# Moving the attention scores one unit later, and their mask from TensorE to ScalarE, in a two-stage transformer kernel

## The chip, the core and the metric

The kernel runs on one core of one Trainium2 chip. Each core has five engines with queues of their own, which run in order and wait for each other through semaphores: TensorE (PE in the profile; its weight loads are PEld), VectorE (DVE), ScalarE (ACT), GpSimd (POOL) and SyncE (SP), which here only issues DMAs. The metric is the device time of one execution in microseconds (us); lower is better.

## What is computed

The input is 8 sequences of 512 tokens with 128 channels. Two blocks follow each other, each with a residual and a layer norm. The first is causal attention with 16 heads. The second, which takes most of the time, is a stack of six layers, each a local attention and a feed-forward:

```
def local_attention(q, k, v):          # windows of 32 queries; keys of the same and the last window
    sim = jnp.einsum('bhwie,bhwje->bhwij', bq, bk2) * QK_SCALE
    sim = jnp.where(mask, -jnp.finfo(sim.dtype).max, sim)
    attn = jax.nn.softmax(sim, -1)
    out = jnp.einsum('bhwij,bhwje->bhwie', attn, bv2)
def attn_layer(x, Wqkv, qs, ksc, Wo):
    q, k, v = jnp.split(x @ Wqkv, 3, -1)          # 16 heads of 64
    q = l2norm(q) * qs ; k = l2norm(k) * ksc      # then rotary tables with scales
    ...
    return out @ Wo
def ffn_layer(x, g, bln, W1, b1, W2, b2):
    ...
    a, gate = jnp.split(xn @ W1 + b1, 2, -1)      # xn is the layer norm of x
    return a * jax.nn.gelu(gate, approximate=False) @ W2 + b2
for i in range(6):
    x = attn_layer(shift_tokens(x), ...) + x
    x = ffn_layer(shift_tokens(x), ...) + x
```

All of it is in float32.

## The kernel before

The stack runs as 48 iterations (6 layers by 8 sequences) of 8 units each, 384 units in all. A unit is 128 tokens by 8 heads. The five engines each have an instruction stream written out by hand, unit after unit, as a function `step(n)`; the order in that function is the order in which the engine works. Step n does different stages of different units: with m = n-1, m2 = n-2, m3 = n-3 it projects unit n, turns (transposes) the normed q and k of unit m, and does softmax and values of unit m2. The feed-forward of the iteration before is fed into the same steps: `ff(n, spot)` issues its pieces at three or four spots in a step. I call the units of an iteration u0 to u7. In u0 to u3 and u7 TensorE has three feed-forward matmuls in its step, in u6 two, in u4 two (one of them small), in u5 one.

Per step, by engine, in order:

- TensorE: project q and k of unit n (L1071), turn the attention output `on` of m3 (L893 on), project v of n (L1085), spot 0, turn k and then q of m (L893 qkr), turn the probabilities `pr` of m2 (L893 pr), spot 1, write the mask of m into the score bank `SB_` by a matmul with the identity (L1112), add the scores of m to it (L1120), multiply the probabilities of m2 with v (L1132, "values" below), spot 2.
- ScalarE: exponential of m2 (L518; in u7 later, behind the third gelu), two copies out of the projection of n, plain (`raw`, L531) and squared (L534), copy `oT` of m3 (L541), two copies of the turned k (`kT`, L553), one of the turned q (`qT`, L556), one of the turned probabilities (`pT`, L561), v (L567). Gelus (L575) at the end of u6 and in u7; they and the exponential need different function tables.
- VectorE: sum of the probabilities (L734, L737), sum of squares (`ss`, L750), two rotary steps (L754, L766), maximum and subtraction of the scores (L774, L778), division of the output (L786), the norm of q and k (`qkr`, L793), and feed-forward pieces between them; L819 and L820 add the attention's output to the stream at the head of u4, L851 and L853 that of the feed-forward at the head of u2.
- GpSimd: rotary product with the sine (L403), clamp (L411), power -0.5 (`rn`, L414). The norm of q and k on VectorE waits for the latter.

Which units pass from stage to stage is guarded by counting semaphores, for instance `pt_copied` (the copy `pT` is there) ahead of the values, and `qt_copied`, `kt_copied` ahead of the scores.

Of the kernel before, what the change touches and what calls it, by code (L numbers as in the profile page):

```python
# [30 lines left out]
P = 128  # L31
# [95 lines left out]
def build(nc, x, wq1_d, wk1_d, wv1_d, wqkv_d, qs_d, ks_d, wo_d, lng_d, lnb_d, w1_d, b1_d, w2_d, b2_d,  # L127
          rot_d, masks_d, ident_d, parts_d, out):
    with ExitStack() as ctx:
# [115 lines left out]
        kt_done, qt_done, kt_copied, qt_copied = sem("kt_done"), sem("qt_done"), sem("kt_copied"), sem("qt_copied")  # L245
        s_done, max_done, sub_done, exp_done = sem("s_done"), sem("max_done"), sem("sub_done"), sem("exp_done")
# [186 lines left out]
        def _(act):  # L433
# [80 lines left out]
            def exponential(m2):  # L514
                act.wait_ge(sub_done, m2 + 1)
                need(act, pt_done, m2)
                need(act, sum_done, m2)
                nc.scalar.activation(pr[:], sm[:], ACT.Exp).then_inc(exp_done, 1)  # L518

            def step(n):  # L520
                l, b, it, u, hf, j = unit_of(n)
                m, m2, m3 = n - 1, n - 2, n - 3
                late = u == 7 and n >= 2 * UNITS - 1
# [12 lines left out]
                if 0 <= m3 < N:  # L536
# [5 lines left out]
                                         SB_.rearrange("p (h t) -> p h t", t=P), ACT.Copy).then_inc(ot_copied, 1)  # L542
                ff(n, 0)
                if 0 <= m2 < N and late:
                    exponential(m2)
# [22 lines left out]
                ff(n, 2)  # L568
# [37 lines left out]
        def _(dve):  # L606
# [132 lines left out]
            def step(n):  # L739
                l, b, it, u, hf, j = unit_of(n)  # L740
                m, m2 = n - 1, n - 2
                late = u == 7 and n >= 2 * UNITS - 1
                ff(n, 0)
                if 0 <= m2 < N and not late:
                    sums(m2)
                if n < N:
# [3 lines left out]
                    nc.vector.tensor_reduce(ss[:], sq, AX.X, ALU.add).then_inc(red_done, 1)  # L750
                    dve.wait_ge(raw_done, n + 1)
# [9 lines left out]
                ff(n, 1)  # L761
# [9 lines left out]
                if 0 <= m < N:  # L771

                    dve.wait_ge(s_done, m + 1)
                    nc.vector.tensor_reduce(mx[:], SB_.rearrange("p (h k) -> p h k", k=2 * WIN), AX.X,  # L774
                                            ALU.max).then_inc(max_done, 1)
                    dve.wait_ge(max_done, m + 1)
                    need(dve, exp_done, m)
                    nc.vector.tensor_tensor(sm[:], SB_.rearrange("p (h k) -> p h k", k=2 * WIN),  # L778
                                            mx[:].unsqueeze(2).broadcast_to([P, HH, 2 * WIN]),
                                            ALU.subtract).then_inc(sub_done, 1)  # L780
# [14 lines left out]
                ff(n, 3)  # L795
# [9 lines left out]
            def ff(n, spot):  # L805

                for f, v in feeds(n):
# [29 lines left out]
                    if (v, spot) == (6, 0):  # L837
# [4 lines left out]
                                                       op0=ALU.mult, op1=ALU.mult).then_inc(xn_done, 1)  # L842
                    if (v, spot) == (7, 2):
                        gated(f, 0, F1)
                    if (v, spot) == (8, 0):
                        gated(f, 1, FB)
                    if (v, spot) == (8, 2):
# [43 lines left out]
        def _(pe):  # L891
# [164 lines left out]
            def step(n):  # L1056
                l, b, it, u, hf, j = unit_of(n)
                m, m2, m3 = n - 1, n - 2, n - 3
                if n < N:
# [13 lines left out]
                    last.then_inc(proj_done, 1)  # L1073
                if 0 <= m3 < N:

                    pe.wait_ge(o_done, m3 + 1)
                    need(pe, sub_done, min(n - 1, N))
                    for h in range(HP):
                        last = turn(SB_[:, h * P:(h + 1) * P], on[:, 2 * h:2 * h + 2, :].rearrange("p h d -> p (h d)"))
# [7 lines left out]
                ff(n, 0)  # L1087
                if 0 <= m < N:
# [6 lines left out]
                    pe.wait_ge(raw_done, min(n + 1, N))  # L1095
                    pe.wait_ge(sq_done, min(n + 1, N))
                    for h in range(HP):
                        last = turn(QK[:, 1, h * P:(h + 1) * P], qkr[:, 2 * h:2 * h + 2, :].rearrange("p h d -> p (h d)"))
                    last.then_inc(qt_done, 1)
                if 0 <= m2 < N:  # L1100

                    pe.wait_ge(exp_done, m2 + 1)
                    for h in range(HP):
                        last = turn(QK[:, 0, h * P:(h + 1) * P], pr[:, 2 * h:2 * h + 2, :].rearrange("p h d -> p (h d)"))
                    last.then_inc(pt_done, 1)
                ff(n, 1)
                if 0 <= m < N:
# [7 lines left out]
                    pe.wait_ge(kt_copied, 2 * m + 2)  # L1115
                    pe.wait_ge(qt_copied, m + 1)
                    for h in range(HP):
                        for w in range(NW):
                            at = mj * P + w * WIN
                            last = nc.tensor.matmul(SB_[32 * w:32 * w + 32, h * P:(h + 1) * P].rearrange("p (r k) -> p r k", r=2),  # L1120
                                                    qT[:, h, 32 * w:32 * w + 32], kT[:, h, :, at:at + 2 * WIN],
                                                    start=False, stop=True, tile_position=(0, 32 * w), skip_group_check=True)
                    last.then_inc(s_done, 1)
                if 0 <= m2 < N:
# [3 lines left out]
                    need(pe, o_done, m2)  # L1128
                    for h in range(HP):
                        for w in range(NW):  # L1130
                            v = vB if w % 2 else vA
                            last = nc.tensor.matmul(OB[32 * w:32 * w + 32, h * P:(h + 1) * P].rearrange("p (r d) -> p r d", r=2), pT[:, h, 32 * w:32 * w + 32],  # L1132
                                                    v[:, 2 * (m2 % NT) + w // 2, :, h],
                                                    start=True, stop=True, tile_position=(0, 32 * w))
                    last.then_inc(pv_done, 1)
                ff(n, 2)

# [19 lines left out]
            def ff(n, spot):  # L1157

                for f, v in feeds(n):
                    l, bb = f // B, f % B  # L1160
                    if (v, spot) == (0, 0):
# [23 lines left out]
                    if v == 3:  # L1185
# [20 lines left out]
                    if (v, spot) == (7, 0):  # L1206
                        pe.wait_ge(gelu_done, f * NF + 1)
                        gate(f, 2, FB)
                    if (v, spot) == (7, 1):
                        pe.wait_ge(gelu_done, f * NF + 2)  # L1210
                        up(f, 0, F1)
                    if (v, spot) == (7, 2):
                        pe.wait_ge(gelu_done, f * NF + 3)
                        up(f, 1, FB)
                    if (v, spot) == (8, 1):
                        pe.wait_ge(h_done, f * NF + 1)
                        up(f, 2, F1)
                    if (v, spot) == (9, 0):
# [3 lines left out]
                        down(f, 0)  # L1222
# [44 lines left out]
```

## Time and profile before

| | us |
|---|---|
| median of 3 runs (lowest to highest) | 4403.42 (4400.56 to 4405.06) |
| the profiled execution's own time | 4403.34 |
| its span, first to last instruction | 4401.5 |
| PE busy in the span | 3960.1 (90%) |
| DVE busy | 3645.0 (83%) |
| ACT busy | 2739.8 (62%) |
| POOL busy | 2834.1 (64%) |

The first attention takes about the first 590 us, the 384 units run from there to about 4310 us, and the last layer norms follow. Busy time of PE is not PE at its peak: matmuls overlap in the records, and a matmul's end is modelled. What can be read well is the start of each group of matmuls, since the next group starts where the one before left the engine. "Slot" below is the time from one group's start to the next one's.

### The profile page before, as it was taken

To read this page: it belongs to the slowest core of one execution; us is meant where nothing else is said; L and a number is where in the kernel's file an instruction comes from. 1 tells how busy PE (TensorE), PEld (TensorE's weight loads), DVE (VectorE), ACT (ScalarE), POOL (GpSimd) and SP (SyncE) were. 2 spreads that over 40 slices of the span, in tenths; PEclk is the share of its full clock that TensorE was granted. 3 is DMA by queue.
4 is the path that set the end of the run, shared out by engine and by line. 5 is a ranking of instruction groups with operands and counts; after the bars stand their busy time and mean duration, and the time that the engine had idled before them with its cause. 6 is when DMAs were issued, how large, how long until landed. Compare 5 with 4: busy or idle time off the path is not lost.

```text
span 4401.5 us, 105367 instructions
## 1 busy us (share of the span) xinstructions
PE 3960.1 (90%) x39307; PEld 2385.4 (54%) x39307; DVE 3645.0 (83%) x4816; ACT 2739.8 (62%) x4410; POOL 2834.1 (64%) x1241
## 2 busy tenths in 40 slices
PE   7888779999999999999999999999999999999995
PEld 3444435555555555555555555555555555555553
DVE  5665668888888888888888888888888888888885
ACT  3444456666666666666666666666666666666663
POOL 1000068777777777777777777777777777777772
PEclk9998989999999999999999999999999999999997
DMA  2000012222222222222222222222222222222221
GB/s 61 6 2 5 0 35 55 55 52 55 69 64 56 53 54 53 74 58 53 55 53 61 69 58 54 53 55 69 65 53 54 55 52 72 58 55 53 52 55 35
DMA packets 282822, 224.97 MB, mean 51 GB/s; under 512 B 68343, under 2 KB 275829, under 8 KB 282357
## 3 DMA queue, kind: packets, MB, share of 16 engines
q1 hardware_dynamic: 282356, 218.70, 19.6%
q8 instruction: 301, 4.93, 0.5%
q14 instruction: 165, 1.34, 0.1%
HBM read 21.33 MB, written 2.10 MB: 5 GB/s over the span
## 4 chain that ended last, share of the span: by engine, by line
issue 54%; POOL 44%; PE 1%; ACT 1%; DVE 0%; POOLq 0%; DVEq 0%; ACTq 0%
POOL heads_qk L403 19%; POOL rn L414 13%; POOL cl L411 10%; POOL frs L396 1%; PE banks L1071 0%; POOLq L124 0%; PE banks L1120 0%; ACT heads_qk L534 0%; PE banks L1132 0%; ACT kT L553 0%; DVE heads_qk L754 0%; POOL tab L387 0%; DVE heads_qk L766 0%; ACT qT L556 0%; PE banks L1192 0%
## 5 line engine op out<-in xcount | busy, mean ns | idle before, releaser
L403 POOL TENSOR_TENSOR heads_qk<-heads_qk,tab 128x1024 f32<-128x1024 f32 x384 | 920.2, 2396 | 746.5 <-ACT heads_qk L531 746.5
L414 POOL TENSOR_TENSOR rn<-cl,neghalf 128x16 f32<-128x16 f32 x384 | 1362.1, 3547 | 32.0
L1071 PE MATMUL banks<-wqkv,stream 128*128 128x512 f32 x1536 | 739.9, 604 | 1.8 <-ACT stream L472 1.3
L518 ACT ACTIVATE pr<-sm 128x512 f32<-128x512 f32 x384 | 241.9, 630 | 717.9 <-DVE sm L778 717.4
L531 ACT ACTIVATE heads_qk<-banks 128x1024 f32<-128x1024 f32 x384 | 392.9, 1023 | 400.6 <-PE banks L1071 395.9
L750 DVE TENSOR_REDUCE ss<-heads_qk 128x16 f32<-128x1024 f32 x384 | 464.1, 1209 | 196.2 <-ACT heads_qk L534 194.9
L793 DVE TENSOR_TENSOR qkr<-heads_qk,rn 128x1024 f32<-128x1024 f32 x384 | 481.9, 1255 | 142.4 <-POOL rn L414 140.6
L553 ACT ACTIVATE kT<-banks 64x512 f32<-64x512 f32 x768 | 454.6, 592 | 153.1 <-PE banks L893 143.6
L754 DVE TENSOR_TENSOR heads_qk<-heads_qk,tab 128x1024 f32<-128x1024 f32 x384 | 537.2, 1399 | 0.0
L1120 PE MATMUL banks<-kT,qT 128*32 128x128 f32 x12288 | 431.8, 282 | 110.7 <-ACT qT L556 93.9
L1120 PEld LDWEIGHTS banks<-kT,qT 128*32 128x32 f32 x12288 | 334.5, 112 | 352.5 <-ACT kT L553 326.8
L411 POOL TENSOR_SCALAR cl<-ss 128x16 f32<-128x16 f32 x384 | 462.5, 1204 | 57.2 <-DVE ss L750 56.6
L893 PEld LDWEIGHTS banks<-ident,qkr 128*128 128x128 f32 x3072 | 358.3, 141 | 256.7 <-issue 214.4
L766 DVE TENSOR_TENSOR heads_qk<-heads_qk 128x1024 f32<-128x1024 f32 x384 | 468.9, 1221 | 10.9 <-POOL heads_qk L403 2.3
L1071 PEld LDWEIGHTS banks<-wqkv,stream 128*128 128x128 f32 x1536 | 280.7, 190 | 320.7 <-issue 319.0
L893 PE MATMUL banks<-ident,qkr 128*128 128x128 f32 x3072 | 409.0, 274 | 38.7 <-DVE qkr L793 19.4
L1132 PE MATMUL banks<-qv,pT 128*32 128x128 f32 x6144 | 417.2, 274 | 0.0
L1147 PE MATMUL banks<-oT,wo 128*128 128x512 f32 x768 | 406.9, 612 | 2.5 <-DVE fh L802 2.5
L1132 PE MATMUL banks<-p_vwin,pT 128*32 128x128 f32 x6144 | 407.4, 274 | 0.0
L1085 PE MATMUL banks<-wqkv,stream 128*128 128x512 f32 x768 | 394.0, 595 | 0.0
L534 ACT ACTIVATE heads_qk<-banks 128x1024 f32<-128x1024 f32 x384 | 391.1, 1019 | 0.0
L487 ACT ACTIVATE p_vwin<-banks 128x256 f32<-128x256 f32 (+3 forms) x512 | 199.8, 439 | 289.7 <-PE banks L963 287.4
(134 smaller groups left out, 7067.7 us busy)
## 6 DMA issues: line engine op xcount, KB each, us to landing
p_vwin<-vn SPq DMA_DIRECT2D x1536, 64.0 KB, 2.1
qv<-vn SPq DMA_DIRECT2D x768, 64.0 KB, 2.1
qv<-vn SPq DMA_DIRECT2D x1344, 32.0 KB, 1.9
wqkv<-in_L_ffn_Wqkv_dram SPq DMA_DIRECT2D x12, 768.0 KB, 5.0
wo<-in_L_ffn_Wo_dram SPq DMA_DIRECT2D x6, 512.0 KB, 4.2
xin<-in_L_attn_x_dram SPq DMA_DIRECT2D x8, 256.0 KB, 2.8
w<-in_L_ffn_W_dram SPq DMA_DIRECT2D x6, 341.0 KB, 3.5
out_dram<-y SPq DMA_DIRECT2D x4, 256.0 KB, 2.3
```

The lines of the kernel that those rows point to most:

```text
L403: pool.tensor_tensor(qs_.rearrange("p (a h) d -> p a h d", a=2), raw.rearrange("p (a h) d -> p a h d", a=2), tab[:, l % 2, 2 * j + 1, :].r ...
L411: pool.tensor_scalar(cl[:], ss[:], 1e-24, None, ALU.max).then_inc(clamp_done, 1)
L414: pool.tensor_tensor(rn[:], cl[:], neghalf[:], ALU.pow).then_inc(rn_done, 1)
L553: nc.scalar.activation(kT[rows, :, r, PAD + mj * P:PAD + (mj + 1) * P], KB[rows, :].rearrange("p (h t) -> p h t", t=P), ACT.Copy).then_inc ...
L750: nc.vector.tensor_reduce(ss[:], sq, AX.X, ALU.add).then_inc(red_done, 1)
L754: nc.vector.tensor_tensor(qc.rearrange("p (a h) d -> p a h d", a=2), raw.rearrange("p (a h) d -> p a h d", a=2), tab[:, l % 2, 2 * j, :].r ...
L766: nc.vector.tensor_tensor(qc.rearrange("p h (t f) -> p h t f", t=2), qc.rearrange("p h (t f) -> p h t f", t=2), qs_.rearrange("p h (t f) - ...
L793: nc.vector.tensor_tensor(qkr[:], qc, rn[:].unsqueeze(2).broadcast_to([P, 2 * HH, D]), ALU.mult).then_inc(norm_done, 1)
L893: return nc.tensor.transpose(dst, src, ident[:])
L1071: last = nc.tensor.matmul(QK[:, i, :], stream[:, batch(b, at, P)], wqkv[:, i * INNER + hf * 512:i * INNER + hf * 512 + 512], start=True, s ...
L1120: last = nc.tensor.matmul(SB_[32 * w:32 * w + 32, h * P:(h + 1) * P].rearrange("p (r k) -> p r k", r=2), qT[:, h, 32 * w:32 * w + 32], kT[ ...
L1132: last = nc.tensor.matmul(OB[32 * w:32 * w + 32, h * P:(h + 1) * P].rearrange("p (r d) -> p r d", r=2), pT[:, h, 32 * w:32 * w + 32], v[:, ...
```

## The change

Four things change in the steps of the units; the rest of the kernel stays.

1. TensorE does the scores of unit m2 right behind the projection of unit n, where it did those of m behind spot 1: they come one step later. The maximum and the subtraction on VectorE move to the head of the step (behind spot 0), the exponential on ScalarE behind the two copies of the projection and the third gelu.
2. The mask matmul is gone but for the very first one. ScalarE writes the mask of the next unit into the score bank by a copy (L560 of the new kernel) behind the copy of the probabilities; the scores are still added to it.
3. The probabilities are turned behind the turns of k and q and behind spot 1; the values follow them directly.
4. Feed-forward pieces change spots, so that spot 1 has a matmul in six of the eight units, and there is a fourth spot on TensorE ahead of the turn of `on`. That turn now goes to the bank of the values.

```diff
--- before.py
+++ after.py
...
@@ ScalarE
...
             def step(n):
...
-                if 0 <= m2 < N and not late:
-                    exponential(m2)
                 if n < N:
...
+                ff(n, 0)
+                if 0 <= m2 < N:
+
+                    act.wait_ge(sub_done, m2 + 1)
+                    need(act, pt_done, m2)
+                    need(act, sum_done, m2)
+                    nc.scalar.activation(pr[:], sm[:], ACT.Exp).then_inc(exp_done, 1)
                 if 0 <= m3 < N:
...
                 if 0 <= m2 < N:
-
-                    act.wait_ge(pt_done, m2 + 1)
-                    need(act, pv_done, m2)
-                    nc.scalar.activation(pT[:].rearrange("p h t -> p (h t)"), QK[:, 0, :], ACT.Copy).then_inc(pt_copied, 1)
+                    probabilities(m2)
                 ff(n, 1)
+                if 0 < m < N:
+
+                    act.wait_ge(sub_done, m)
+                    first = 0 if m % NT else 2 * WIN
+                    nc.scalar.activation(SB_.rearrange("p (h k) -> p h k", k=2 * WIN),
+                                         masks[:, first:first + 2 * WIN].unsqueeze(1).broadcast_to([P, HH, 2 * WIN]),
+                                         ACT.Copy).then_inc(mask_done, 1)
+                ff(n, 2)
...
@@ VectorE
...
                 ff(n, 0)
-                if 0 <= m2 < N and not late:
-                    sums(m2)
+                if 0 <= m2 < N:
+
+                    dve.wait_ge(s_done, m2 + 1)
+                    nc.vector.tensor_reduce(mx[:], SB_.rearrange("p (h k) -> p h k", k=2 * WIN), AX.X,
+                                            ALU.max).then_inc(max_done, 1)
...
                 if n < N:
...
                     nc.vector.tensor_reduce(ss[:], sq, AX.X, ALU.add).then_inc(red_done, 1)
+                if 0 <= m2 < N and not late:
+                    sums(m2)
+                ff(n, 1)
...
@@ TensorE
...
                     last.then_inc(proj_done, 1)
+                if 0 <= m2 < N:
...
+                    need(pe, mask_done, m2)
+                    pe.wait_ge(kt_copied, 2 * m2 + 2)
+                    pe.wait_ge(qt_copied, m2 + 1)
+                    for h in range(HP):
...
+                    last.then_inc(s_done, 1)
+                ff(n, 3)
                 if 0 <= m3 < N:
...
-                    pe.wait_ge(raw_done, min(n + 1, N))
-                    pe.wait_ge(sq_done, min(n + 1, N))
                     for h in range(HP):
                         last = turn(QK[:, 1, h * P:(h + 1) * P], qkr[:, 2 * h:2 * h + 2, :].rearrange("p h d -> p (h d)"))
                     last.then_inc(qt_done, 1)
+                ff(n, 1)
                 if 0 <= m2 < N:
...
+                    turn_probabilities(m2)
 
                     pe.wait_ge(pt_copied, m2 + 1)
...
-                if 0 <= m < N:
-
-                    mj = m % NT
-                    need(pe, ot_copied, m - 1)
-                    mask = maskb[:, 0:2 * WIN] if mj else maskb[:, 2 * WIN:4 * WIN]
-                    nc.tensor.matmul(SB_.rearrange("p (h k) -> p h k", k=2 * WIN), identb[:],
-                                     mask.unsqueeze(1).broadcast_to([P, HH, 2 * WIN]), start=True, stop=False,
-                                     skip_group_check=True)
```

On TensorE, here is unit u1 in an iteration, from the projection of q and k to the first two matmuls of the values (fh,w is the down projection of the feed-forward; x16 counts matmuls as the program has them). Before:

```order
L1071 MATMUL banks<-wqkv,stream 128x512 x2
L893 MATMUL banks<-ident,on 128x128 x4
L1085 MATMUL banks<-wqkv,stream 128x512
L1153 MATMUL banks<-fh,w 128x512 x2
L893 MATMUL banks<-ident,qkr 128x128 x8
L893 MATMUL banks<-ident,pr 128x128 x4
L1153 MATMUL banks<-fh,w 128x512
L1112 MATMUL banks<-maskb,identb 128x512
L1120 MATMUL banks<-kT,qT 32x128 x16
L1132 MATMUL banks<-qv,pT 32x128
L1132 MATMUL banks<-p_vwin,pT 32x128
```

And the same unit in the changed kernel, on TensorE, from the projection to the values:

```order
L1077 MATMUL banks<-wqkv,stream 128x512 x2
L1092 MATMUL banks<-kT,qT 32x128 x16
L899 MATMUL banks<-ident,on 128x128 x4
L1107 MATMUL banks<-wqkv,stream 128x512
L1159 MATMUL banks<-fh,w 128x512
L899 MATMUL banks<-ident,qkr 128x128 x8
L1159 MATMUL banks<-fh,w 128x512
L899 MATMUL banks<-ident,pr 128x128 x4
L1132 MATMUL banks<-qv,pT 32x128
L1132 MATMUL banks<-p_vwin,pT 32x128
```

The scores (kT,qT) have gone from ahead of the values to behind the projection, the mask is gone, and nothing stands between the turn of the probabilities (ident,pr) and the values.

On ScalarE, here is u7, from the copies of the projection to the copy of the probabilities. Before, with the third gelu (fg, 85 rows) and the table load ahead of the exponential:

```order
L531 ACTIVATE heads_qk<-banks 128x1024
L534 ACTIVATE heads_qk<-banks 128x1024
L541 ACTIVATE oT<-banks 128x4x128
L575 ACTIVATE fg<-banks,be 85x512
L518 ACT_TABLE_LOAD
L518 ACTIVATE pr<-sm 128x512
L553 ACTIVATE kT<-banks 64x4x128 x2
L556 ACTIVATE qT<-banks 128x512
L561 ACTIVATE pT<-banks 128x512
```

The same on ScalarE in the changed kernel, up to the mask's copy:

```order
L523 ACTIVATE heads_qk<-banks 128x1024
L526 ACTIVATE heads_qk<-banks 128x1024
L580 ACTIVATE fg<-banks,be 85x512
L534 ACT_TABLE_LOAD
L534 ACTIVATE pr<-sm 128x512
L540 ACTIVATE oT<-banks 128x4x128
L549 ACTIVATE kT<-banks 64x4x128 x2
L552 ACTIVATE qT<-banks 128x512
L573 ACTIVATE pT<-banks 128x512
L560 ACTIVATE banks<-masks 128x512
```

The exponential stands ahead of `oT` here, and the mask's copy is new; in the other units the order is the same without gelu and table load.

On VectorE, here is the border between u1 and u2 in the changed kernel, from the norm of q and k of u1 to the sum of squares of u2:

```order
L800 TENSOR_TENSOR qkr<-heads_qk,rn 128x1024
L857 SCALAR_TENSOR_TENSOR stream<-banks,b,stream 64x512
L859 SCALAR_TENSOR_TENSOR stream<-banks,b,stream 64x512
L752 TENSOR_REDUCE mx<-banks 128x8
L756 TENSOR_TENSOR sm<-banks,mx 128x512
L763 TENSOR_REDUCE ss<-heads_qk 128x16
```

Before, the sum of the probabilities (`lsum`) stood behind the two additions to the stream, and maximum and subtraction came near the end of the step; now the maximum, the subtraction and the sum of squares stand right behind these additions.

## Rows read from the trace of the kernel before

**Rows 1.** Chain that ended last: start, length in us, what (three of its pieces).

```profile
1046.08 5.55 issue
...
1122.79 5.55 issue
...
2136.01 7.04 issue
```

**Rows 2.** Timeline of TensorE, unit u2: start, busy us, engine, line, operation.

```profile
2080.43 1.98 PE L1071 MATMUL banks<-wqkv,stream 128*128 128x512 f32 x4
2082.25 0.60 PE L893 MATMUL banks<-ident,on 128*128 128x128 f32 x4
...
2083.54 1.02 PE L1147 MATMUL banks<-oT,wo 128*128 128x512 f32 x2
2084.40 1.04 PE L893 MATMUL banks<-ident,qkr 128*128 128x128 f32 x8
2085.28 0.60 PE L893 MATMUL banks<-ident,pr 128*128 128x128 f32 x4
2085.71 1.02 PE L1147 MATMUL banks<-oT,wo 128*128 128x512 f32 x2
2086.57 0.38 PE L1112 MATMUL banks<-maskb,identb 128*128 128x512 bf16 x1
2087.02 1.08 PE L1120 MATMUL banks<-kT,qT 128*32 128x128 f32 x32
2087.89 0.27 PE L1132 MATMUL banks<-qv,pT 128*32 128x128 f32 x1
...
2089.86 1.88 PE L1071 MATMUL banks<-wqkv,stream 128*128 128x512 f32 x4
```

**Rows 3.** Timeline of ScalarE, the same unit.

```profile
2082.45 1.02 ACT L531 ACTIVATE heads_qk<-banks 128x1024 f32<-128x1024 f32 x1 [0.69 <-PE banks L1071]
...
2085.04 1.21 ACT L553 ACTIVATE kT<-banks 64x512 f32<-64x512 f32 x2 [0.16 <-PE banks L893]
2086.28 0.60 ACT L556 ACTIVATE qT<-banks 128x512 f32<-128x512 f32 x1
2086.77 0.59 ACT L561 ACTIVATE pT<-banks 128x512 f32<-128x512 f32 x1
```

**Rows 4.** Timelines of TensorE, VectorE and ScalarE, from u1's values to the exponential.

```profile
2079.41 0.27 PE L1132 MATMUL banks<-qv,pT 128*32 128x128 f32 x1
...
2079.68 0.69 DVE L774 TENSOR_REDUCE mx<-banks 128x8 f32<-128x512 f32 x1 [0.76 <-PE banks L1120]
2080.40 0.69 DVE L778 TENSOR_TENSOR sm<-banks,mx 128x512 f32<-128x512 f32 x1
...
2081.13 0.63 ACT L518 ACTIVATE pr<-sm 128x512 f32<-128x512 f32 x1 [1.75 <-DVE sm L778]
```

**Rows 5.** Timelines of ScalarE and TensorE, u7 of the same iteration.

```profile
2131.24 0.69 ACT L575 ACTIVATE fg<-banks,be 85x512 f32<-85x512 f32 x1
2131.95 1.28 ACT L518 ACT_TABLE_LOAD   x1
...
2133.93 0.70 PE L893 MATMUL banks<-ident,pr 128*128 128x128 f32 x4 [1.99 <-ACT pr L518]
```

**Rows 6.** Windows around such a wait: PE, PEld, DVE, ACT, POOL busy, granted clock, DMA.

```profile
1275.00:1277.00 2.00, 2.00 (x5) 0.52 (x3) 1.18 (x3) 1.78 (x4) 1.94 (x1) 0.50 0.04 8
```

**Rows 7.** Timeline of TensorE, u4.

```profile
2106.59 1.08 PE L1120 MATMUL banks<-kT,qT 128*32 128x128 f32 x32 [0.92 <-ACT qT L556]
```

**Rows 8.** Timelines of VectorE and GpSimd, head of u2.

```profile
2082.88 0.73 DVE L851 SCALAR_TENSOR_TENSOR stream<-banks,b,stream 64x512 f32<-64x512 f32 x1
...
2084.44 0.69 DVE L734 TENSOR_REDUCE lsum<-pr 128x8 f32<-128x512 f32 x1
...
2085.28 1.18 DVE L750 TENSOR_REDUCE ss<-heads_qk 128x16 f32<-128x1024 f32 x1
...
2087.78 3.86 POOL L414 TENSOR_TENSOR rn<-cl,neghalf 128x16 f32<-128x16 f32 x1
```

More of the change, by code:

```diff
@@ L245, in build @@
         kt_done, qt_done, kt_copied, qt_copied = sem("kt_done"), sem("qt_done"), sem("kt_copied"), sem("qt_copied")
+        mask_done = sem("mask_done")
         s_done, max_done, sub_done, exp_done = sem("s_done"), sem("max_done"), sem("sub_done"), sem("exp_done")
@@ L512, in _ @@
             act.wait_ge(params_in, 16 * DEPTH * (3 + 2 * NF))
[L514 to L518, printed above, removed]
             def step(n):
@@ L541, in step @@
                     nc.scalar.activation(oT[:, hf3 * HP:(hf3 + 1) * HP, j3 * P:(j3 + 1) * P],
[L542 to L545, printed above, removed]
+                                         OB.rearrange("p (h t) -> p h t", t=P), ACT.Copy).then_inc(ot_copied, 1)
                 if 0 <= m < N:
@@ L567, in step, with probabilities @@
                     nc.scalar.activation(vn[:, n % 3].rearrange("p r h d -> p (r h d)"), VB, ACT.Copy).then_inc(v_copied, 1)
-                ff(n, 2)
+            def probabilities(m2):
+                act.wait_ge(pt_done, m2 + 1)
+                need(act, pv_done, m2)
+                nc.scalar.activation(pT[:].rearrange("p h t -> p (h t)"), QK[:, 0, :], ACT.Copy).then_inc(pt_copied, 1)
             def gelu(f, c, bank):
@@ L1073, in step @@
                     last.then_inc(proj_done, 1)
+                if 0 <= m2 < N:
+                    if m2 == 0:
+                        nc.tensor.matmul(SB_.rearrange("p (h k) -> p h k", k=2 * WIN), identb[:],
+                                         maskb[:, 2 * WIN:4 * WIN].unsqueeze(1).broadcast_to([P, HH, 2 * WIN]),
+                                         start=True, stop=False, skip_group_check=True)
+                    need(pe, mask_done, m2)
+                    pe.wait_ge(kt_copied, 2 * m2 + 2)
+                    pe.wait_ge(qt_copied, m2 + 1)
+                    for h in range(HP):
+                        for w in range(NW):
+                            key = m2 % NT * P + w * WIN
+                            last = nc.tensor.matmul(SB_[32 * w:32 * w + 32, h * P:(h + 1) * P].rearrange("p (r k) -> p r k", r=2),
+                                                    qT[:, h, 32 * w:32 * w + 32], kT[:, h, :, key:key + 2 * WIN],
+                                                    start=False, stop=True, tile_position=(0, 32 * w), skip_group_check=True)
+                    last.then_inc(s_done, 1)
+                ff(n, 3)
                 if 0 <= m3 < N:
                     pe.wait_ge(o_done, m3 + 1)
-                    need(pe, sub_done, min(n - 1, N))
                     for h in range(HP):
-                        last = turn(SB_[:, h * P:(h + 1) * P], on[:, 2 * h:2 * h + 2, :].rearrange("p h d -> p (h d)"))
+                        last = turn(OB[:, h * P:(h + 1) * P], on[:, 2 * h:2 * h + 2, :].rearrange("p h d -> p (h d)"))
                     last.then_inc(ot_done, 1)
@@ L1099, in step @@
                     last.then_inc(qt_done, 1)
+                ff(n, 1)
                 if 0 <= m2 < N:
[L1102 to L1107, printed above, removed]
-                    mj = m % NT
-                    need(pe, ot_copied, m - 1)
-                    mask = maskb[:, 0:2 * WIN] if mj else maskb[:, 2 * WIN:4 * WIN]
-                    nc.tensor.matmul(SB_.rearrange("p (h k) -> p h k", k=2 * WIN), identb[:],
-                                     mask.unsqueeze(1).broadcast_to([P, HH, 2 * WIN]), start=True, stop=False,
-                                     skip_group_check=True)
[L1115 to L1124, printed above, removed]
+                    turn_probabilities(m2)
                     pe.wait_ge(pt_copied, m2 + 1)
                     pe.wait_ge(vwin_in[m2 % 2], landed(m2))
-                    need(pe, o_done, m2)
+                    need(pe, ot_copied, m2)
                     for h in range(HP):
@@ L1136, in step, with turn_probabilities @@
                 ff(n, 2)
+            def turn_probabilities(m2):
+                pe.wait_ge(exp_done, m2 + 1)
+                for h in range(HP):
+                    last = turn(QK[:, 0, h * P:(h + 1) * P], pr[:, 2 * h:2 * h + 2, :].rearrange("p h d -> p (h d)"))
+                last.then_inc(pt_done, 1)
             def gate(f, c, bank):
@@ L1160, in ff @@
                     l, bb = f // B, f % B
-                    if (v, spot) == (0, 0):
+                    if (v, spot) == (0, 1):
                         need(pe, h_done, f * NF - 1)
@@ L1184, in ff @@
                         out(f, 4)
-                    if v == 3:
+                    if v == 3 and spot < 3:
                         out(f, 5 + spot)
@@ L1222, in ff @@
                         down(f, 0)
+                    if (v, spot) == (9, 1):
                         down(f, 1)
-                    if (v, spot) == (9, 1):
+                    if (v, spot) == (9, 2):
                         down(f, 2)
```

39 lines of the change are left out of this document (18 added, 21 removed).

## The prediction

> **What bounds the kernel now.** I read the chain that ended last first. It is cut into thousands of pieces, but it repeats: one piece of 5.55 or about 7 us recurs in every iteration of eight units, and from one to the next, at the same place, an iteration takes 1122.79 - 1046.08 = 76.71 us [rows 1]. The pieces of 7.02 to 7.04 us (24 in the chain) are the same piece 1.48 us longer; more of them below. So the kernel is 48 times such an iteration, and what a unit takes decides.
>
> Then the timeline of TensorE over one unit [rows 2]. The slots follow each other with no hole: projection of q and k 1.82, `on` and v together 1.29, feed-forward 0.86, turns of k and q 0.88, of the probabilities 0.43, feed-forward 0.86, mask 0.45, scores 0.87, and 1.97 for the values and one more feed-forward; in all 9.43. The values alone take 1.02 (from 2079.41 in [rows 4] to 2080.43 in [rows 2]), which leaves 0.95 for the feed-forward behind them: leaving the small matmuls costs 0.10 over 0.86 (the projection behind them has it too: 1.72 without it).
>
> It looks as if TensorE were the bound by its own work, and the mask's 0.45 to be had. The timeline of ScalarE beside it says otherwise [rows 3]. The turns of k and q start at 2084.40; kT is copied 0.64 later, qT 1.24 after that, and the scores start 0.74 after qT's start, 2.62 behind the turns. The work laid between (0.88 + 0.43 + 0.86 + 0.45 = 2.62) fills this exactly, the mask among it. In u4, which has no feed-forward at spot 1, the same chain shows as a wait of 0.92 for qT [rows 7]. So the path through a unit is: projection, `on`, v, feed-forward, turns of k and q, **copies by ScalarE**, scores, values, feed-forward. The copy pT (0.49 behind qT) ends under the scores' 0.87 and costs nothing.
>
> The third place is u7. ScalarE does the gelu, loads a table (1.28) and only then the exponential, and TensorE waits 1.99 us for it [rows 5]. After such a wait the granted clock is sometimes 0.50, that is 1.2 in place of 2.4 GHz, for two more us and longer [rows 6]; these are the 24 longer pieces, 1.48 us each.
>
> **The change, part by part.** I put the end of the projection at 0 and count with the slots above.
>
> *A regular unit (u1, u3).* Scores 0.87, leaving them 0.10 (taken from the values' exit), `on` and v 1.29, feed-forward 0.86: the turns of k and q start at 3.12. Then k, q, feed-forward, probabilities: 0.88 + 0.86 + 0.43, so TensorE is through 2.17 later. ScalarE meanwhile does kT at +0.64, qT at +1.88 and pT at +2.37; the turned probabilities are there at 2.17 plus the lag of 0.20 that kT has too [rows 2, 3], so both are ready at the same time. The values start 0.74 after pT's start, as the scores did after qT's: +3.11. **TensorE stands 0.94 us, with nothing in the queue ahead of the values.** Before, mask and scores lay there. The unit takes 1.72 + 3.12 + 3.11 + 1.02 + 0.95 = 9.92, where the same sum for before gives 9.33 (9.43 less the exit). The mask is saved, but it lay inside the wait for qT; the path gains the copy pT (0.49) and an exit.
>
> Is the exponential in time? The maximum starts 0.27 behind the end of the scores, the subtraction 0.72 after it, the exponential 0.73 after that [rows 4]: at 1.14, 1.86, 2.59. `oT` follows about 0.5 later and kT another 0.5, at 3.6, just ahead of 3.12 + 0.64 = 3.76. It costs nothing here. VectorE must be free at 1.14: the sum of squares now starts at 2.47, `rn` ends 6.36 after such a start [rows 8], at 8.83, and qkr (1.1) at 10.0, which is 0.1 into the next unit. Free.
>
> *u0* comes behind u7's values with no feed-forward between: 10.02. *u2:* VectorE's two additions to the stream take 1.56 [rows 8] and start at 0.1, so the maximum starts at 1.64 and not at 1.14; kT goes from 3.76 to 4.1: 10.28. *u4:* two such additions at the same place, 0.3 late: 10.22. Without a feed-forward at spot 1 the wait ahead of the values is 3.11 + 0.3 - 1.31 = 2.1. *u5:* no spot 0 either; kT waits for the exponential and `oT` and starts at 3.6, values at 3.6 + 2.47 = 6.06, wait 2.5; unit 9.8. *u6:* no feed-forward behind the values: 8.97. *u7:* gelus and mask of u6 make ScalarE about 0.3 late for the first copy; squares end, gelu at 2.35, exponential 2.00 later (gelu 0.71, table 1.28, [rows 5]), `oT`, kT at 5.35, values at 7.82: 1.82 + 7.82 + 1.02 = 10.66. The wait for the exponential is gone (it ends at 5.0, the probabilities' turn comes at 5.7), in its place stand 1.7 for pT.
>
> Sum: 10.02 + 9.92 + 10.28 + 9.92 + 10.22 + 9.8 + 8.97 + 10.66 = 79.79, against 76.71: **+3.08 per iteration, +148 us for 48.**
>
> *The clock.* The 24 losses at u7 go with the wait there: -24 x 1.48 = -36. Waits of 2.1 in u4 and 2.5 in u5 come; 1.99 at u7 lost the clock in 24 of 47 iterations, 0.92 in u4 in none (no longer piece there). The nearest row is u7's, so I take 24 losses in each of the two: +71. Bounds: none, and all 96 (+142).
>
> *The rest.* The mask on ScalarE is one more copy like pT (0.49 apart) behind the chain, in an engine that is idle over a third of the time; it is done more than 3 us before the scores that need it, so `mask_done` is not waited for; if it were, TensorE would stand right behind the projection. v's copy comes half a us later and is needed two units on. The DMAs that spread v are issued by SyncE as before. The bank that the turn of `on` goes to now is free, since `oT` is copied well ahead of the values. The waits for `raw` and the squares ahead of k bind only in u5, under its other wait. Entry into the scores behind a wide matmul is not shown: 0 at least, and at most what the mask's slot has beyond half of a feed-forward's 0.86 passes, 0.45 - 0.21 = 0.24. Since the scores started exactly when qT allowed, I take 0. The Trainium skill ("TensorE: Matmul & The Clock Gate", Part 3, The mechanism) says that a weight load runs under matmuls in flight only where the row groups differ or the background buffer is free; all 128 rows are in use on both sides here, which speaks for something over 0, at most 0.24 x 8 x 48 = 92 us by this bound, 4678 in all.
>
> The profiled execution took 4403.3 (span 4401.5), 0.1 from the median. 4403.3 + 148 - 36 + 71 = **4586**.
>
> **Rivals.**
> - *The clock holds* (0.22): no losses in u4 and u5. For it: waits under 1 us never cost any, and only half of those at u7 did. 4403.3 + 148 - 36 = 4515.
> - *More is lost* (0.13): the entry costs up to 0.24, or u4 and u5 lose the clock nearly always: 4640 to 4740.
> - *Faster* (0.12): the values do not wait for pT, as ScalarE's copies come earlier than the chain of [rows 3] lets them. Without the waits of 0.94 in five units, 0.36 more in u2, and 2.1, 2.5 and 1.7, the iteration loses 11.3 us; u4 to u6 would then be held at about 8.7 by GpSimd (sine from 1.3 on, `rn` up to 8.83), which gives back 2.7. 79.8 - 8.6 = 71.2, less 36 us of clock: about 4103. It needs more than a third of the 11.3 us covered to pass the present time. Against it: kT, qT and pT need the one engine in that order, and the lag is a row.
> - *About the same* (0.08): waits partly covered, 4395 to 4470. 0.03 of it lies within 0.2% (9 us), about what a measurement can tell from no change.
> - The forecast has 0.45.
>
> The range: no clock loss and no exit cost (0.10 x 8 x 48 = 38 off 4515) give 4477, losses in every u4 and u5 with half of the entry 4657 + 46 = 4703. With the upper half of the partly covered cases it is 4440 to 4700, which leaves out the faster 0.12, 0.04 below and 0.04 above. Slower 0.85, same 0.03, faster 0.12.
>
> **What the changed profile would show.** Right: the values' group waiting for pT about 0.9 us in u0 to u3 and u6, 2 and more in u4 and u5; units of 9.9 us with u7 near 10.7; no wait for the exponential; no wait for `mask_done`; granted clock at half behind u4 and u5. Wrong: a wait at the scores, VectorE late for the maximum in every unit, or values that start at once behind the turned probabilities.

## The result, and the profile after

The change makes the kernel slower:

| | before | after |
|---|---|---|
| median of 4 runs (lowest to highest), us | 4402.51 (4400.56 to 4405.06) | 4578.94 (4574.62 to 4580.24) |
| ratio to before, 95% interval | | 1.0412 [1.0392, 1.0431] |
| profiled execution / its span, us | 4403.34 / 4401.5 | 4577.91 / 4576.1 |

The page's first part for the changed kernel, busy time, share of the span and instructions of each engine:

```profile
PE 3988.9 (87%) x38924; PEld 2319.5 (51%) x38924; DVE 3565.1 (78%) x4816; ACT 2927.7 (64%) x4793; POOL 2228.8 (49%) x1241
```

PE's share falls from 90% to 87%, and ACT gains 188 us, 0.49 for each of the mask's 383 copies. No engine is full: of the 174.6 us that the span is longer PE is busy for 28.8, and the rest it waits. What is waited for stands in the chain that ended last. This is its piece over one iteration without a loss of clock, its first projection, then one regular unit (u1), and the projection behind the last unit (start, length, what):

```profile
742.40 1.91 PE banks L1077 x4
...
752.62 1.72 PE banks L1077 x4
754.34 1.01 PE banks L1092 x32
755.35 0.59 PE banks L899 x4
755.93 0.86 PE banks L1107 x2
756.80 0.86 PE banks L1159 x2
757.65 0.45 PE banks L899 x4
...
758.13 0.46 ACT kT L549
...
758.74 0.59 ACT kT L549
...
759.36 0.60 ACT qT L552
759.96 0.51 ACT pT L573
...
760.51 1.08 PE banks L1132 x32
...
762.65 1.72 PE banks L1077 x4
...
822.06 1.91 PE banks L1077 x4
```

Read it from the top: projection, scores, `on`, v, a feed-forward, the first half of the turns, then four copies by ScalarE in a row (kT in two halves, qT, pT), the values, a feed-forward, and the next projection 10.03 us after the last. In [rows 1] the chain of before went along GpSimd and showed only the period; here it lies on the path itself. The iteration takes 822.06 - 742.40 = 79.66, where it took 76.71.

TensorE's timeline shows where that leaves holes: the first two groups of u1 and its end, then the values of u4, u5 and u7, and last those of u5 in the next iteration; for both of u5 also what follows them (the bracket is the idle time before, and what ended it).

```profile
2298.78 1.88 PE L1077 MATMUL banks<-wqkv,stream 128*128 128x512 f32 x4
2300.59 1.08 PE L1092 MATMUL banks<-kT,qT 128*32 128x128 f32 x32
...
2303.82 1.04 PE L899 MATMUL banks<-ident,qkr 128*128 128x128 f32 x8
...
2305.55 0.60 PE L899 MATMUL banks<-ident,pr 128*128 128x128 f32 x4
2306.84 0.30 PE L1132 MATMUL banks<-qv,pT 128*32 128x128 f32 x1 [0.69 <-ACT pT L573]
...
2336.91 0.30 PE L1132 MATMUL banks<-qv,pT 128*32 128x128 f32 x1 [1.53 <-ACT pT L573]
...
2346.70 0.30 PE L1132 MATMUL banks<-qv,pT 128*32 128x128 f32 x1 [2.03 <-ACT pT L573]
...
2347.71 1.12 PE L1206 MATMUL banks<-fdg,ones 128*128 128x512 f32 x2
2348.67 1.88 PE L1077 MATMUL banks<-wqkv,stream 128*128 128x512 f32 x4
...
2367.30 0.30 PE L1132 MATMUL banks<-qv,pT 128*32 128x128 f32 x1 [1.23 <-ACT pT L573]
...
2426.37 0.30 PE L1132 MATMUL banks<-qv,pT 128*32 128x128 f32 x1 [2.03 <-ACT pT L573]
...
2427.74 2.08 PE L1206 MATMUL banks<-fdg,ones 128*128 128x512 f32 x2
2429.61 2.25 PE L1077 MATMUL banks<-wqkv,stream 128*128 128x512 f32 x4
```

[rows 2] had no hole, and the one wait of [rows 5] was for the exponential. Now every unit waits for pT. From the turn's start (2305.55) to the values' (2306.84) are 1.29 us, of which the turn's own slot takes 0.43; 0.86 is empty. In all, these waits are the largest of TensorE's (engine, line, what; us in total, times, longest):

```profile
PE banks L1132 <- ACT pT L573: 402.6, 384, 2.0
```

ScalarE in the same u1 shows the queue:

```profile
2304.45 1.21 ACT L549 ACTIVATE kT<-banks 64x512 f32<-64x512 f32 x2
2305.69 0.60 ACT L552 ACTIVATE qT<-banks 128x512 f32<-128x512 f32 x1
2306.19 0.60 ACT L573 ACTIVATE pT<-banks 128x512 f32<-128x512 f32 x1
```

kT starts 0.63 behind the turn of k, qT 1.24 later, pT 0.50 later, and the values 0.65 behind pT's start. Against [rows 3] one copy has been added ahead of what TensorE waits for.

Two us from 0.6 behind the start of u5's values, without a loss and with one (busy PE, PEld, DVE, ACT, POOL, granted clock, DMA):

```profile
2347.30:2349.30 2.00, 2.00 (x24) 1.08 (x13) 2.00 (x3) 0.35 (x1) 0.48 (x1) 1.00 0.06 16
2427.00:2429.00 2.00, 2.00 (x20) 1.10 (x11) 2.00 (x3) 0.32 (x1) 0.44 (x1) 0.50 0.09 24
```

After the same wait of 2.03 us the second stretch ran at half the clock, 1.2 in place of 2.4 GHz: the two small matmuls of L1206 take 1.87 to the projection's start, and 0.96 where the clock held (2347.71 to 2348.67). In the 47 iterations behind the first, u5 takes 11.39 to 11.70 us in 31, 10.61 in four in which the clock had fallen in u4 already, and 9.75 in the other 12. u4 takes 10.05 and is longer in 7, u7 in none.

### The profile page after: what moved, and what is told of

It is laid out like the page before. It is cut to its first block, busy times and chain, and to the rows that moved or that the text cites. A ratio compares the mean times of both kernels' runs of the same rounds, so it can differ in the third digit from the quotient of the medians.

```text
span 4576.1 us, 104611 instructions
## 1 busy us (share of the span) xinstructions
PE 3988.9 (87%) x38924; PEld 2319.5 (51%) x38924; DVE 3565.1 (78%) x4816; ACT 2927.7 (64%) x4793; POOL 2228.8 (49%) x1241
## 4 chain that ended last, share of the span: by engine, by line
PE 52%; ACT 24%; issue 19%; DVE 2%; POOL 1%; SPq 1%; DMA 0%; ACTq 0%; POOLq 0%; DVEq 0%
PE banks L1077 14%; ACT kT L549 9%; PE banks L1132 8%; PE banks L1092 7%; PE banks L899 6%; PE banks L1107 5%; PE banks L1153 5%; ACT qT L552 4%; ACT pT L573 4%; PE banks L1159 2%; ACT fg L580 2%; PE banks L1206 2%; ACT L580 1%; ACT L534 1%; PE banks L1202 1%
## 5 line engine op out<-in xcount | busy, mean ns | idle before, releaser
L404 POOL TENSOR_TENSOR heads_qk<-heads_qk,tab 128x1024 f32<-128x1024 f32 x384 | 906.4, 2360 | 1490.5 <-ACT heads_qk L523 1490.5
L415 POOL TENSOR_TENSOR rn<-cl,neghalf 128x16 f32<-128x16 f32 x384 | 1127.1, 2935 | 32.1 <-POOL cl L412 0.2
L1077 PE MATMUL banks<-wqkv,stream 128*128 128x512 f32 x1536 | 784.5, 635 | 2.9 <-ACT stream L473 1.3
L1132 PE MATMUL banks<-qv,pT 128*32 128x128 f32 x6144 | 418.4, 278 | 402.6 <-ACT pT L573 402.6
L752 DVE TENSOR_REDUCE mx<-banks 128x8 f32<-128x512 f32 x384 | 265.6, 692 | 559.3 <-PE banks L1092 559.3
L1132 PEld LDWEIGHTS banks<-qv,pT 128*32 128x32 f32 x6144 | 312.2, 110 | 493.6 <-ACT pT L573 493.6
L1077 PEld LDWEIGHTS banks<-wqkv,stream 128*128 128x128 f32 x1536 | 301.3, 204 | 360.8 <-issue 359.1
L772 DVE TENSOR_TENSOR heads_qk<-heads_qk,tab 128x1024 f32<-128x1024 f32 x384 | 466.6, 1215 | 0.5 <-issue 0.5
L1092 PEld LDWEIGHTS banks<-kT,qT 128*32 128x32 f32 x12288 | 315.2, 110 | 299.5 <-issue 299.0
L1092 PE MATMUL banks<-kT,qT 128*32 128x128 f32 x12288 | 419.4, 278 | 0.0
L1132 PE MATMUL banks<-p_vwin,pT 128*32 128x128 f32 x6144 | 418.5, 278 | 0.0
L1107 PE MATMUL banks<-wqkv,stream 128*128 128x512 f32 x768 | 394.1, 595 | 0.0
```

The lines of the kernel that those rows point to most:

```text
L404: pool.tensor_tensor(qs_.rearrange("p (a h) d -> p a h d", a=2), raw.rearrange("p (a h) d -> p a h d", a=2), tab[:, l % 2, 2 * j + 1, :].r ...
L415: pool.tensor_tensor(rn[:], cl[:], neghalf[:], ALU.pow).then_inc(rn_done, 1)
L772: nc.vector.tensor_tensor(qc.rearrange("p (a h) d -> p a h d", a=2), raw.rearrange("p (a h) d -> p a h d", a=2), tab[:, l % 2, 2 * j, :].r ...
L1077: last = nc.tensor.matmul(QK[:, i, :], stream[:, batch(b, at, P)], wqkv[:, i * INNER + hf * 512:i * INNER + hf * 512 + 512], start=True, s ...
L1107: nc.tensor.matmul(VB.rearrange("p (r h d) -> p r h d", r=2, d=D), stream[:, batch(b, at, P)], wv, start=True, stop=True).then_inc(v_done, 1)
```

## The experiments

Theory A in the expectations is the prediction's: the values wait for pT, which ScalarE copies behind kT and qT. All kernels but one are variants of the changed one.

**The turn earlier on TensorE.** It moves only the turn of the probabilities ahead of the feed-forward at spot 1.

```diff
-                ff(n, 1)
                 if 0 <= m2 < N:
                     turn_probabilities(m2)
+                ff(n, 1)
+                if 0 <= m2 < N:
                     pe.wait_ge(pt_copied, m2 + 1)
```

> The changed kernel with the probabilities turned ahead of spot 1, so that a feed-forward matmul stands between the turn and the values; ScalarE's order stays. Theory A (ScalarE's chain kT, qT, pT sets when the values start, wherever the turn stands): no change, 4579 within 15 us, the values still start 3.02 us behind the turns of k and q in u0 to u3. Theory B (the turn itself comes too late behind the feed-forward matmul): 0.85 less in six units, 0.85 x 6 x 48 = 245 us faster, about 4335.

4576.65 us (one run), every unit, where it has no loss of clock, within 0.05 of the changed kernel's. TensorE:

```profile
2212.44 1.04 PE L899 MATMUL banks<-ident,qkr 128*128 128x128 f32 x8
2213.32 0.60 PE L899 MATMUL banks<-ident,pr 128*128 128x128 f32 x4
...
2215.45 0.30 PE L1133 MATMUL banks<-qv,pT 128*32 128x128 f32 x1 [0.68 <-ACT pT L573]
```

The probabilities are turned 0.88 behind k and not 1.73, and the values still start 3.01 behind the turn of k. With ScalarE's order as it is, when they are turned does not matter; when ScalarE reaches them does.

**The copy earlier on ScalarE.** pT ahead of kT and qT; TensorE as in the changed kernel.

```diff
+                if 0 <= m2 < N:
+                    probabilities(m2)
                 if 0 <= m < N:
...
                     nc.scalar.activation(qT[:].rearrange("p h t -> p (h t)"), QK[:, 1, :], ACT.Copy).then_inc(qt_copied, 1)
-                if 0 <= m2 < N:
-                    probabilities(m2)
```

> The changed kernel with ScalarE's copy pT ahead of kT and qT (these are needed only one step later); TensorE's order stays. Theory A: u0 to u3 and u6 stay at their length, since the turn ends just when qT's copy did; u4 gains 0.86, u5 1.4, u7 0.5, 2.8 x 48 = 134 us, and the clock losses of u4 and u5 (69 us) go with their waits: about 4376. Theory B (the turn is late): no change in any unit, 4579.

4596.6 us (one run). u0 to u3 are unchanged at 10.05, as A has it, since pT now waits for a turn that TensorE issues behind its feed-forward. The total missed by some 220 us: I had counted the gains in u4, u5 and u7 and overlooked who else waits behind pT, and in u4 the clock, which was to hold, fell in 40 of 47 iterations (some 64 us in u4 and u5). The waits name the first:

```profile
PE banks L1077 <- ACT qT L554: 85.3, 101, 1.2
...
PE banks L1202 <- ACT fsq L587: 55.7, 48, 1.5
```

The projection writes the bank out of which qT is copied, and where no feed-forward lies between values and projection it waits 0.84. In u4 the copy `fsq`, which the layer norm's mean (L1202) needs, stands behind kT and qT and is 1.15 late. So this run alone does not price the copy's place.

**Both.** The two edits above together.

> Both edits of the two runs before: the turn ahead of spot 1 and pT copied first. Theory A: the wait ahead of the values goes in u0 to u3 and u6 (0.85 each), u4 gains 0.86, u5 1.4, u7 1.3, together 7.8 x 48 = 375 us, and 69 us of clock losses: about 4135, faster than before the change (4403). Theory B: the same as the first run, about 4335. Theory C (the changed kernel is slow because ScalarE has the mask and an exponential ahead of its copies): both stay, so hardly faster than 4579.

4387.53 us (10 runs), ratio 0.9973 [0.9963, 0.9984]. In a regular unit the wait for pT is gone:

```profile
2312.64 0.30 PE L1133 MATMUL banks<-qv,pT 128*32 128x128 f32 x1
...
2324.04 1.05 PE L1203 MATMUL banks<-mean_w,fsq 128*128 128x1 f32 x8 [1.15 <-ACT fsq L587]
...
2342.58 1.95 PE L1077 MATMUL banks<-wqkv,stream 128*128 128x512 f32 x4 [0.73 <-ACT qT L554]
```

u0 to u3 take 9.27, 0.76 less each. In these units neither edit alone gave anything: the turn on TensorE and the copy on ScalarE were ready at the same time, and both had to move. The total was expected near 4135, some 252 us less. The same two waits as above (the last two rows) are 131 of these, 75.4 and 55.7; a wait for the exponential in u7 is 32; and the clock still fell in u4, in 24 of 47 iterations, some 38. The rest is not broken down here.

**u4 too.** There the turn of the probabilities goes ahead of that of k and q, as no feed-forward covers it.

```diff
+                if 0 <= m2 < N and u == 4:
+                    turn_probabilities(m2)
                 if 0 <= m < N:
...
-                if 0 <= m2 < N:
+                if 0 <= m2 < N and u != 4:
                     turn_probabilities(m2)
```

> The run before, with the probabilities of u4 turned ahead of k and q, since u4 has nothing at spot 1. Theory A: u4 loses another 0.8 us, 38 us in all, about 4095; theories B and C expect no difference to the run before.

4324.28 us (4 runs), ratio 0.9837 [0.982, 0.9854]. u4 falls from 10.42 without a loss to 9.73, and it loses the clock in 7 iterations instead of 24. The total of 4095 missed as before: u6 and u7, at 10.38 and 9.75, did not move.

**The copies sorted by who waits.** On top of the last, q is turned and copied ahead of k, and spot 1 of ScalarE (`fsq` in u4) stands ahead of both. This beats both kernels if the two waits are all that is left.

```diff
+                ff(n, 1)
                 if 0 <= m < N:
...
-                    act.wait_ge(kt_done, m + 1)
+                    act.wait_ge(qt_done, m + 1)
                     need(act, s_done, m)
+                    nc.scalar.activation(qT[:].rearrange("p h t -> p (h t)"), QK[:, 1, :], ACT.Copy).then_inc(qt_copied, 1)
+                    act.wait_ge(kt_done, m + 1)
```

> The fastest version so far (turn ahead of spot 1, pT first, u4's turn ahead of k and q) with two waits taken away that its trace shows and that I had not counted: in u4 the feed-forward's variance waits for the square fsq, which stands behind kT and qT now, so fsq goes right behind pT; in u6 and u7 the next projection waits 0.73 us for the copy qT, so q is turned and copied ahead of k. Theory A with these two waits: u4 from 9.73 to about 8.7, u7 from 9.75 to about 9.0, u6 stays as ScalarE is busy with gelus there; 1.75 x 48 = 84 us less than that version's 4324: about 4240. If they were not what held u4 and u7: 4315 to 4330.

4213.42 us (4 runs, 4210.87 to 4219.17), ratio 0.9581 [0.9565, 0.9597], an iteration 73.42. Its units are 9.27 four times, then 8.71, 8.41, 10.23 and 8.98; but for u2 at the five borders between layers, the clock lengthens none of them. TensorE in u4 has no hole left:

```profile
2621.74 0.30 PE L1135 MATMUL banks<-qv,pT 128*32 128x128 f32 x1
2622.84 1.05 PE L1205 MATMUL banks<-mean_w,fsq 128*128 128x1 f32 x8
```

and of the 402.6 us of waits for pT, 36.4 remain, as in the run before; the largest of its waits is now that for the exponential:

```profile
PE banks L899 <- ACT pr L534: 62.2, 50, 1.3
...
PE banks L1135 <- ACT pT L573: 36.4, 53, 0.7
```

**The mask back on TensorE, in the changed kernel.** ScalarE's copy is out, and the mask's matmul stands ahead of the scores.

```diff
-                if 0 < m < N:
...
-                                         ACT.Copy).then_inc(mask_done, 1)
...
-                    need(pe, mask_done, m2)
+                    need(pe, sub_done, m2)
+                    first = 0 if m2 % NT else 2 * WIN
+                    nc.tensor.matmul(SB_.rearrange("p (h k) -> p h k", k=2 * WIN), identb[:],
```

> The changed kernel with the mask written by TensorE again, right ahead of the scores; ScalarE's mask copy is gone. Theory A: behind the projection the mask matmul lies on the path, 0.2 to 0.36 us in every unit (its slot of 0.45 before, less the entry into the scores), 80 to 140 us slower, 4660 to 4720. Theory C (ScalarE's mask copy is what slows the units): faster than 4579, by up to 0.5 x 8 x 48 = 190 us.

4650.1 us (one run), 10 below what A expected at least. u0 to u4 take 10.24 to 10.27, 0.22 more. TensorE:

```profile
2247.95 1.88 PE L1070 MATMUL banks<-wqkv,stream 128*128 128x512 f32 x4
2249.66 0.38 PE L1077 MATMUL banks<-maskb,identb 128*128 128x512 bf16 x1
2249.97 1.08 PE L1085 MATMUL banks<-kT,qT 128*32 128x128 f32 x32
```

The mask's slot is 0.31 and the projection's 1.71, where the projection that runs into the scores directly takes 1.81 (2298.78 to 2300.59 in the timeline after). So on this path the mask is worth 0.31 - 0.09 = 0.22 a unit: its move to ScalarE did save time here, and is not what made the kernel slower.

**The mask alone moved, in the kernel before.** ScalarE writes the mask behind the exponential, `on` is turned in the bank of the values, and the scores stay where they were.

```diff
+                if 0 < m < N:
+                    act.wait_ge(sub_done, m)
...
+                                         ACT.Copy).then_inc(mask_done, 1)
...
-                    need(pe, ot_copied, m - 1)
-                    mask = maskb[:, 0:2 * WIN] if mj else maskb[:, 2 * WIN:4 * WIN]
...
+                    need(pe, mask_done, m)
```

> The kernel before with part 2 of the change alone: ScalarE writes the mask (behind the exponential), and the turn of the attention output goes to the bank of the values; everything else stays as it was before. Theory A (the mask lay inside the wait for qT): the scores still start 2.62 us behind the turns of k and q, no change within 0.3%, 4390 to 4415. Rival D (TensorE was the bound by its own work, and the mask's slot is saved): 0.45 x 8 x 48 = 170 us faster, about 4230.

4388.89 us (10 runs), ratio 0.9984 [0.9968, 1.0001]. All eight units are as long as before to 0.01 us. On TensorE:

```profile
2069.13 1.04 PE L901 MATMUL banks<-ident,qkr 128*128 128x128 f32 x8
...
2071.75 1.08 PE L1127 MATMUL banks<-kT,qT 128*32 128x128 f32 x32 [0.28 <-ACT qT L564]
...
2091.32 1.08 PE L1127 MATMUL banks<-kT,qT 128*32 128x128 f32 x32 [1.14 <-ACT qT L564]
```

The scores start 2.62 behind the turn of k, exactly as in [rows 2]: a wait for qT stands where the mask was, and in u4 it is 1.14 and not 0.92 [rows 7]. An instruction taken out of a stretch whose end another engine sets gives nothing. The interval includes 1, so the median shows no gain; in the profiled executions u7 lost the clock in 15 iterations of 47 here and in 24 before.

**v's matmul twice, in the changed kernel.** In u4 and u5 a second matmul fills part of the hole ahead of the values.

```diff
+                    if u not in (4, 5):
+                        last.then_inc(v_done, 1)
...
+                if n < N and u in (4, 5):
+                    nc.tensor.matmul(VB.rearrange("p (r h d) -> p r h d", r=2, d=D), stream[:, batch(b, at, P)], wv,
+                                     start=True, stop=True).then_inc(v_done, 1)
```

> The changed kernel with the projection of v issued a second time in u4 and u5, at spot 1 behind the turns of k and q, with the same result; 0.86 us of TensorE work inside the waits of 2.1 and 2.5 us. Theory A (the longer u4 and u5 are clock losses after long waits): the units keep their short length of 10.05 and 9.75 nearly always, 50 to 70 us faster, 4510 to 4530, in spite of more work. Rival: the longer ones are due to something else in the units (a DMA or VectorE), no change or slower, 4575 to 4600.

4504.74 us (one run), 74 less with 96 matmuls more. The units are the changed kernel's without losses (10.03 four times, 10.06, 9.75, 9.52, 10.22), and in 46 iterations u4 never takes more than 10.06 and u5 never more than 9.76: neither lost the clock once. TensorE's extra work lies wholly under the wait for ScalarE, of which 0.69 is left in u4 and 1.27 in u5, and the losses are a cost of the hole and not of u4's or u5's work.

## Why the prediction came out as it did

**The path.** The prediction put the values behind kT, qT and pT, 3.11 behind the turn of k; they start 3.02 behind (0.09 sooner: the values follow pT's start by 0.65, not 0.74). Turning earlier alone changed nothing, both together took 0.76 from a regular unit. That part is shown.

**The units.** Predicted and measured, in us (starts of `raw`; the changed kernel without losses):

| | u0 | u1 | u2 | u3 | u4 | u5 | u6 | u7 | sum |
|---|---|---|---|---|---|---|---|---|---|
| predicted | 10.02 | 9.92 | 10.28 | 9.92 | 10.22 | 9.8 | 8.97 | 10.66 | 79.79 |
| measured | 10.03 | 10.03 | 10.03 | 10.03 | 10.05 | 9.75 | 9.52 | 10.22 | 79.66 |

ScalarE is late for `raw` at the head of u7, which shifts the last two: by the projections on TensorE u6 takes 9.07 and u7 10.58. The sum is 0.13 off, but two of its steps missed with opposite signs, and that they nearly cancel is luck.

*The entry into the scores*, taken as 0 with a bound of 0.24, is 0.09: behind a feed-forward the projection's slot is 1.81 ahead of the scores, where it was 1.72 ahead of the turn of `on` before (1.71 ahead of the mask in the run with the mask back). With exits of the scores and of `on` and v 0.04 and 0.06 longer than I took and the values 0.09 sooner, a regular unit gets 0.11 more than predicted. By the reordering rule of the Trainium skill ("TensorE: Matmul & The Clock Gate", Part 3, The mechanism), weight loads are pulled ahead only where row groups or weight buffer allow it; the measured 0.09 speaks for something in this direction, and at 0.09 x 384 = 35 us it is well under the bound of 92.

*VectorE's lateness* in u2 (0.36) and u4 (0.3) did not come. The step that failed is `rn` ending 6.36 behind the sum of squares [rows 8]. VectorE's timeline in u1 of the changed kernel, with the second addition and the maximum of u2, and GpSimd's beside it:

```profile
2303.08 1.21 DVE L763 TENSOR_REDUCE ss<-heads_qk 128x16 f32<-128x1024 f32 x1
2304.20 0.68 DVE L739 TENSOR_REDUCE lsum<-pr 128x8 f32<-128x512 f32 x1
...
2310.49 0.76 DVE L859 SCALAR_TENSOR_TENSOR stream<-banks,b,stream 64x512 f32<-64x512 f32 x1
2311.77 0.69 DVE L752 TENSOR_REDUCE mx<-banks 128x8 f32<-128x512 f32 x1 [0.52 <-PE banks L1092]
```

```profile
2304.37 0.25 POOL L412 TENSOR_SCALAR cl<-ss 128x16 f32<-128x16 f32 x1 [0.21 <-DVE ss L763]
2304.71 2.93 POOL L415 TENSOR_TENSOR rn<-cl,neghalf 128x16 f32<-128x16 f32 x1
```

`rn` ends at 2307.64, 4.56 behind the sum's start; the norm is done sooner, the additions end at 2311.25, and the maximum waits for the scores, not for VectorE. I had added up durations of instructions that were slow because of what ran beside them (the last section shows it); the change moved the reduction `lsum` to that place.

**The waits.** Empty ahead of the values: 0.86 in a regular unit (0.94 predicted; the bracket says 0.69, since it counts from the modelled end of the turn), and by the brackets 1.53 in u4 (2.1; of the 0.57 between them 0.3 is the lateness that did not come, 0.09 the sooner values and 0.17 the bracket's way of counting), 2.03 in u5 (2.5), 1.23 in u7 (1.7). There is no wait for `mask_done` and none for the exponential in u7, as predicted.

**The clock.** 36 us were to go with the wait in u7, and did: it has no loss. 24 losses of 1.48 were to come in each of u4 and u5, 71 us. Measured over 47 iterations are 13.4 us in u4 and 55.9 in u5, 69 in all: the sum was right and its parts were not, 7 losses at a wait of 1.53 (1.40 to 3.17 us each, with what they take from u5) and 31 at 2.03 (1.64 to 1.95). That the two errors cancel is luck. That they are losses behind the waits and not something else, the second matmul for v shows: with the holes cut short 74 us go.

Together: 4403.3 + 48 x 2.95 - 36 + 69 = 4578, against 4577.91 for the profiled execution and 4586 on record.

**The rivals.** *The clock holds* (4515) is what the run with v twice measured, 4504.74, but not what the change did. *More is lost* (4640 to 4740) needed the entry at its bound or nearly every u4 and u5; they were 0.09, and 38 of 94. *Faster*, 4103, needed the values not to wait for pT. In the version with sorted copies they hardly wait any more, and it takes 4213.42; it needs another order on two engines.

## What to carry to other kernels

Before counting a removed instruction as a gain, look for what fixes the start of the group behind it: the mask's 0.45 lay inside a wait for copies, so moving it alone changed no unit, while in the new order, where nothing waited there, it was worth 0.22. When a stage is moved, the order on the engine that copies between stages has to move with it: ask for each copy who waits for it, and who waits for the bank it reads, and sort by that; here this, with the turns on TensorE in the order that goes with it, made the difference between 1.041 and 0.958. A stage priced from durations that stood beside other work has to be priced again for its new neighbours.

## What the runs showed of the hardware

GpSimd's clamp of 128x16 takes 1.22 us at the median before and 0.25 after, the power behind it 3.85 and 2.93. Durations of the clamp's 384 instructions (ns: lowest, median, highest; first and last start), before and after:

```profile
L411 POOL TENSOR_SCALAR cl<-ss x384: 242/1222/1246, 596.2 to 4310.7; 128x16 f32<-128x16 f32 x192
```

```profile
L412 POOL TENSOR_SCALAR cl<-ss x384: 244/253/1157, 588.4 to 4485.5; 128x16 f32<-128x16 f32 x192
```

With the mask alone moved in the kernel before, the median is 1226. The trace of the kernel before shows what the long ones wait for: 383 of the 384 start while VectorE's rotary product L754 runs, which reads two tiles of SBUF, and each of them ends 0.11 us behind the end of that product. In the changed kernel one clamp starts beside the same product and takes 1.16; 335 start beside the reduction `lsum`, which reads one tile, and 47 beside nothing, and these take 0.24 to 0.26. The power goes the same way: 3.73 to 3.86 where it starts beside the second rotary step, 2.93 beside `lsum` or nothing. The Trainium skill ("GPSIMD Engine Reference", 1. Specifications) says that GpSimd shares its SBUF interfaces with VectorE and contends with VectorE's instructions that have two SBUF inputs. The rows agree, with 0.97 us at the median for the clamp and 0.92 for the power; no run here changed this by itself.

TensorE's granted clock fell to 0.50 behind waits with quite different odds. In the changed kernel it did so behind 31 of 47 waits of 2.03 us (three of them 1.85 to 1.99), 7 of 47 of 1.53 and none of 1.23. The wait of 1.99 in u7 lost it in 24 iterations of 47 before and in 15 with the mask alone moved. The length of one wait does not settle it: in the run with u4 too, the wait for `fsq` in u4 is only 1.03, and the clock fell behind 7 of 47; with both edits, where a wait of 0.69 for pT comes 2.2 us ahead of one of 1.15 for `fsq`, it fell behind 24. With v projected twice, the 1.27 left in u5 never lost it. What decides which of them lose it was not settled.
